# Two batches through one correlation, and the gate as columns of the output projection

**Profile.** The page is one execution under the profiler, slowest core; times in us unless marked ns, Lnnn a source line. Parts: engine busy times, 40 slices in busy tenths (PEclk is TensorE's granted clock), DMA queues, the critical chain, the costliest instruction groups (busy, mean ns, idle before and its releaser), DMA issues.

```text
span 448.9 us, 7288 instructions
## 1 busy us (share of the span) xinstructions
PE 376.0 (84%) x2526; PEld 274.4 (61%) x2526; DVE 263.6 (59%) x661; ACT 181.5 (40%) x381; POOL 159.2 (35%) x145
## 2 busy tenths in 40 slices
PE   0899998999799799798979867815999999999805
PEld 0646765566456565455525834614999999999604
DVE  3558664479984369966999768584222222222265
ACT  1324565435443335231321252421655666666303
POOL 3204354325232212105410411105466666665400
PEclk9999999999999999996999659855999999999958
DMA  8910000000000057000009142021222222222197
GB/s 243 391 47 1 1 1 1 1 0 2 1 1 1 1 143 233 0 1 1 0 4 324 50 140 95 0 94 60 71 95 94 96 95 95 89 89 72 58 294 280
DMA packets 23349, 36.68 MB, mean 82 GB/s; under 512 B 7345, under 2 KB 16433, under 8 KB 22929
## 3 DMA queue, kind: packets, MB, share of 16 engines
q1 hardware_dynamic: 17184, 23.76, 15.6%
q0 software_dynamic: 3952, 10.37, 7.6%
q10 hardware_dynamic: 2176, 2.10, 1.4%
HBM read 26.91 MB, written 9.31 MB: 81 GB/s over the span
## 4 chain that ended last, share of the span: by engine, by line
PE 55%; DVE 23%; issue 8%; DMA 5%; POOL 4%; ACT 2%; SPq 2%; DVEq 0%; POOLq 0%; ACTq 0%
PE ps L1273 18%; PE ps L1521 12%; PE ps L1533 11%; PE ps L1376 5%; DMA cols<-in_L_conv_bv_dram 2%; POOL tiles L496 2%; PE ps L1501 2%; PE ps L1491 2%; DVE top_of L836 2%; DMA tiles<-expert_rows_dram 2%; PE ps L1655 1%; PE ps L1480 1%; POOL l L490 1%; DVE work L875 1%; DVE u_h L849 1%
## 5 line engine op out<-in xcount | busy, mean ns | idle before, releaser
L1521 PE MATMUL ps<-late 128*128 128x128 f32 x468 | 78.4, 281 | 0.0
L1521 PEld LDWEIGHTS ps<-late 128*128 128x128 f32 x468 | 74.9, 197 | 5.7
L496 POOL TENSOR_TENSOR tiles<-tiles 128x512 f16<-128x512 f32 x32 | 38.3, 1218 | 87.0 <-ACT tiles L669 87.0
L1533 PE MATMUL ps<-l,late 128*128 x234 | 69.1, 381 | 0.0
L1152 DVE TENSOR_TENSOR late<-ps,qk 128x256 f32<-128x256 f32 x39 | 16.5, 424 | 79.5 <-PE ps L1533 79.5
L727 ACT ACTIVATE late<-ps,b_sb 128x128 f32<-128x128 f32 x117 | 34.4, 365 | 46.8 <-PE ps L1521 46.8
L1376 PE MATMUL ps<-u_h,tiles 128*128 128x256 f16 x256 | 46.2, 279 | 6.4 <-DVE u_l L850 6.4
L544 POOL DMA_INDIRECT expert_rows_dram<-late,idx x39 | 38.4, 985 | 32.0 <-DVE late L1152 32.0
L540 POOL DMA_INDIRECT late<-token_rows_dram,idx x39 | 37.9, 971 | 29.6 <-DVE idx L1114 18.1
L1273 PE MATMUL ps<-l 128*128 128x512 f16 x192 | 44.2, 380 | 0.7 <-DVE l L753 0.7
L719 ACT ACTIVATE late<-l 128x768 f32 x39 | 32.8, 843 | 13.4 <-issue 13.4
(11 more groups left out here) (305 smaller groups left out, 695.2 us busy)
## 6 DMA issues: line engine op xcount, KB each, us to landing
l<-in_L_ffn_W_dram SPq DMA_DIRECT2D x16, 384.0 KB, 5.7
l<-in_x_dram SPq DMA_DIRECT2D x4, 512.0 KB, 8.4
token_rows_dram<-val SPq DMA_DIRECT2D x2, 1024.0 KB, 4.0
tiles<-expert_rows_dram SPq DMA_DIRECT2D x8, 256.0 KB, 4.9
work<-expert_rows_dram SPq DMA_DIRECT2D x8, 256.0 KB, 7.6
...
```

The costliest lines, as they stand in the source:

```text
L496: PL.tensor_tensor(Pt[1][:, n % 2, s], prob[:, n % 2, s], Pt[0][:, n % 2, s], ALU.subtract).then_inc(p_low, 1)
L1521: last = PE.matmul(psh[s % 2][:, m * P:(m + 1) * P], w1_now[s % 2][:, k * H + m * P:k * H + (m + 1) * P], xT[:, s % 2, k * P:(k + 1) * P], ...
L1533: last = PE.matmul(psy[s % 2], hf[:, s % 3, m * P:(m + 1) * P], weight_out(s, m), start=(m == 0), stop=(m == HC - 1))
```

**Timings so far.**

| what | value |
|---|---|
| median of 3 runs | 450.31 us |
| the profiled execution's own time | 450.71 us |
| its span, first to last instruction | 448.9 us |
| mean granted clock of TensorE | 0.924 |
| TensorE busy | 376.0 us (84%) |
| VectorE busy | 263.6 us (59%) |
| ACT busy | 181.5 us (40%) |
| GpSimd busy | 159.2 us (35%) |

**Reference program.**

```python
Q, K, V = proj(Wq, bq), proj(Wk, bk), proj(Wv, bv)      # of _ln_t(t)
corr = irfft(rfft(Q) * conj(rfft(K)))                   # over the 1024 tokens
w, delays = top_k(corr.mean(axis=-1), k)                # per batch and head
w = softmax(w)
ctx = sum over the k delays of w * (V shifted by the delay)
t = t + ctx @ Wo.T + bo
```

**Change tried.**

- **One correlation for both.** `correlate`, `delays`, `w_fold` and `weight_spectrum` run once, for 16 heads (`BH`). TensorE projects batch 1 in one go ahead of it. `apply_delays` becomes `delay_weights` (once) and products per batch and half, all on VectorE.
- **The gate as columns.** The gate's scores are linear in the tokens up to the norm's scale, so they are computed from the tokens ahead of the attention (`turn_tokens` and `gate` now stand around the correlation and wait for `sums_taken`), and what the attention adds comes out of the output projection: its weights get 8 more columns, the product of `Wo` and the gate's weights (`gate_columns`, at step 13 of the attention loop; the mean `gate_means` at step 11). `t1` has 264 columns, the last 8 for the scores.
- **Fp32.** The inverse transform and the output projection take fp32 operands (one product in place of three of fp16 parts). The splits of Y, of the context and of `Wo` go, with `y_hi`, `cx_hi`, `context_low` and `weigh_imaginary`. The fp32 inverse table is loaded at the start, in place of two fp16 ones. The inverse makes the even frequencies of both channel halves first, then the odd ones.
- **`keep_busy`**: products of 512 columns whose result nobody reads, at six places in TensorE's order: 6 ahead of the correlation's wait, 8 between `T` and `W`, 20 ahead of `inverse(0)`, 14 and 24 around `rank`, 16 after `perm`. Each product takes `qkvW` in fp16.
- Statistics of the tokens have a buffer for each batch; experts are loaded four at once after the attention, and four once batch 0's inverse is taken.

The core of the diff: the ring, the products of the delay weights, VectorE's order, TensorE's parts and order.

```diff
         PHASE2 = len(RING)
-        for args in [("Q0", 2 * NT, "A"), ("D1_0", 2, "V", 1), ("D1_1", 2, "V", 1), ("C0", 2, "V"), ("Q1", 2 * SPLIT, "A"),
-                     ("wgm", 1, "V"), ("T0", 1, "V"), ("W0", 1, "V"), ("Q1", 2 * (NT - SPLIT), "A"), ("I0", 4, "V"), ("C1", 2, "V"),
-                     ("O0", 8, "V"), ("T1", 1, "V"), ("W1", 1, "V"), ("YT0", 4, "A"), ("gate0", 2, "V"), ("I1", 4, "V"), ("O1", 4, "V"),
-                     ("YT1", 1, "A"), ("O1", 4, "V"), ("YT1", 3, "A"), ("gate1", 2, "V"), ("rank", 1, "V"), ("perm", 1, "V")]:
+        for args in [("Q0", 2 * NT, "A"), ("D1_0", 2, "V", 1), ("D1_1", 2, "V", 1), ("Q1", 2 * NT, "A"), ("YT0", 4, "A"), ("YT1", 4, "A"),
+                     ("C", 2, "V"), ("gate0", 2, "V"), ("gate1", 2, "V"), ("T", 1, "V"), ("W", 1, "V"), ("I0", 4, "V"), ("I1", 4, "V"),
+                     ("O0", 8, "V"), ("O1", 8, "V"), ("rank", 1, "V"), ("perm", 1, "V")]:
             ring(*args)
...
-            for e in range(2):
+            for e in range(4):
...
-                expert_load(e)
-            wait_taken(sp, fills("gate0")[1])
-            for e in range(6, 8):
+            wait_taken(sp, FIRST["I0"] + 3)
+            for e in range(4, 8):
...
+            def apply_delays(b, halves=(1, 0)):
+
+                xs = slice(b * HEADS, (b + 1) * HEADS)
+                direct = wh_raw[:, :].rearrange("p (a i x) -> p a i x", i=2, x=BH)[:, :, 0, xs]
+                turned, last_turn = (wh[:, n, :].rearrange("p (a x) -> p a x", x=BH)[:, :, xs] for n in (0, 3))
+
+                def wide(ap, a):
+                    return ap[:, a, :].unsqueeze(3).to_broadcast([P, 2, HEADS, DK])
 
                 def heads(ap):
                     return ap.rearrange("p a (h d) -> p a h d", d=DK)
 
...
+                for half in halves:
+                    a = slice(2 * half, 2 * half + 2)
+                    vr, vi = heads(val[b][:, 0::2, :][:, a, :]), heads(val[b][:, 1::2, :][:, a, :])
+                    yr, yi = heads(Y32[b][:, 0::2, :][:, a, :]), heads(Y32[b][:, 1::2, :][:, a, :])
+                    rr, ii, ri, ir = (heads(t[:, a, :]) for t in (*prod[b], *prod_pool[b]))
+                    V.tensor_tensor(rr, vr, wide(direct, a), ALU.mult)
+                    V.tensor_tensor(ii, vi, wide(turned, a), ALU.mult)
+                    step(V.tensor_tensor(ri, vr, wide(turned, a), ALU.mult))
+                    V.tensor_tensor(yr, rr, ii, ALU.subtract)
+                    step(V.tensor_tensor(ir, vi, wide(last_turn, a), ALU.mult))
+                    V.tensor_tensor(yi, ri, ir, ALU.add).then_inc(y_ready[b], 1)
+
...
             fold_tokens(1)
             xf_low(1)
-            cross_spectrum(0)
+            cross_spectrum(0, (0,))
             x_low(1, 0)
             x_low(1, 1)
-            delays(0)
+            cross_spectrum(0, (1,))
             out_bias_low()
-            f = FIRST["wgm"]
-            full(f)
-            V.tensor_tensor(wg_sb[:, :, :], wg_sb[:, :, :], bank(f)[:, 0:E].unsqueeze(1).to_broadcast([P, CC, E]), ALU.subtract).then_inc(v_taken, 1)
-            w_fold(0)
+            cross_spectrum(1)
+            delays()
+            gate_take(0)
+            gate_take(1)
+            w_fold()
+            delay_weights()
             apply_delays(0)
-            cross_spectrum(1)
-            inverse(0)
-            delays(1)
+            apply_delays(1, (1,))
+            inverse_even(0)
+            apply_delays(1, (0,))
+            inverse_odd(0)
+            inverse_even(1)
+            inverse_odd(1)
             add_attention(0)
-            w_fold(1)
-            for j in range(0, 6):
-                V.bn_stats(tst[:, j, :], t1[:, 0, j, :])
-            apply_delays(1)
-            gate_take(0)
-            token_stats(0, 6)
+            token_stats(0, NT - 1)
             token_shift(0)
-            inverse(1)
+            add_attention(1)
+            token_stats(1, NT - 1)
             gate_order(0)
-            add_attention(1, stats=True)
-            dve.wait_ge(yn_ready, 1)
-            token_stats(1, NT - 1)
             token_shift(1)
-            gate_take(1)
             gate_order(1)
             route()
...
+            def keep_busy(dst, n):
+
+                for _ in range(n):
+                    PE.matmul(dst, qkvW[0][:, 0, 0:P], qkvW[0][:, 0, 0:512], start=True, stop=True)
...
+
+                dst = fill("C")
+                keep_busy(dst, 6)
+                pe.wait_ge(spec_ready, B)
                 for which in range(2):
...
-                    last = PE.matmul(dst[:, j * HEADS:(j + 1) * HEADS], dspace[b][1][0:HEADS, j * P:(j + 1) * P], by_sum[:, :], start=True, stop=True)
+                    last = PE.matmul(dst[:, j * BH:(j + 1) * BH], dspace[1][0:BH, j * P:(j + 1) * P], by_sum[:, :], start=True, stop=True)
                 last.then_inc(filled, 1)
-                wait_taken(pe, FIRST[f"T{b}"])
-                dst = fill(f"W{b}")
+                dst = fill("W")
+                keep_busy(dst, 8)
+                wait_taken(pe, FIRST["T"])
...
+                    if m == 0:
+                        keep_busy(dst, 0 if b else 20)
+                    pe.wait_ge(y_ready[b], 1)
                     for which in range(2):
-                        last = product(dst[:, which * QUARTER:(which + 1) * QUARTER],
-                                       [(hl(Y, S, 4 + 2 * which + k, cs_), tuple(even(t, which, k) for t in inv)) for k in range(2)])
+                        for k in range(2):
+                            last = PE.matmul(dst[:, which * QUARTER:(which + 1) * QUARTER], Y32[b][:, 4 + 2 * which + k, m * P:(m + 1) * P],
+                                             even(inv32, which, k), start=(k == 0), stop=(k == 1))
                     last.then_inc(filled, 1)
...
+            def out_project(b):
+
                 pe.wait_ge(bo_ready, 1)
-                for j in chunks:
-                    if j in (0, NT // 2):
-                        pe.wait_ge(cx_low1, 2 * b + 1 + 2 * j // NT)
-                    product(fill(f"O{b}")[:, 0:C], [(hl(cx, S, k, slice(j * P, (j + 1) * P)), hl(woW, S, k, S)) for k in range(CC)],
-                            [(ones[:, :], t) for t in bo16]).then_inc(filled, 1)
+                for j in range(NT):
+                    if j == 0:
+                        wait_taken(pe, FIRST[f"I{b}"] + 2)
+                        pe.wait_ge(cx_half, b + 1)
+                    if j == NT // 2:
+                        wait_taken(pe, FIRST[f"I{b}"] + 3)
+                    dst = fill(f"O{b}")[:, 0:C + E]
+                    for k in range(CC):
+                        PE.matmul(dst, cx32[b][:, k, j * P:(j + 1) * P], woW[:, k, :], start=(k == 0), stop=False)
+                    for i, row in enumerate(bo16):
+                        last = PE.matmul(dst, ones[:, :], row, start=False, stop=(i == 1))
+                    last.then_inc(filled, 1)
...
+            def gate_columns():
+
+                wait_taken(pe, FIRST["wgm"])
+                dst = fill("woWg")
+                for m in range(CC):
+                    for o in range(CC):
+                        PE.matmul(dst[:, m * E:(m + 1) * E], raw(7, o)[:, m * P:(m + 1) * P], wg_sb[:, o, :], start=(o == 0), stop=(o == CC - 1))
+                for o in range(CC):
+                    last = PE.matmul(dst[0:1, CC * E:(CC + 1) * E], bo_col[:, o:o + 1], wg_sb[:, o, :], start=(o == 0), stop=(o == CC - 1))
                 last.then_inc(filled, 1)
...
             project(0)
             spectra(1, 0)
             spectra(1, 1)
-            correlate(0)
-            project(1, range(SPLIT))
-
-            pe.wait_ge(consts_made, 2)
-            pe.wait_ge(ffn_in, 64)
-            dst = fill("wgm")
-            for k in range(CC):
-                last = PE.matmul(dst[:, 0:E], mean_of_all[:, :], wg_sb[:, k, :], start=(k == 0), stop=(k == CC - 1))
-            last.then_inc(filled, 1)
-            weight_spectrum(0)
-            project(1, range(SPLIT, NT))
+            project(1)
+            for b in range(B):
+                for k in range(4):
+                    turn_tokens(b, k)
+            correlate()
+            for b in range(B):
+                for half in range(2):
+                    gate(b, half)
+            weight_spectrum()
             inverse(0)
-            correlate(1)
+            inverse(1)
             out_project(0)
-            weight_spectrum(1)
-            for k in range(4):
-                turn_tokens(0, k)
-            gate(0, 0)
-            gate(0, 1)
-            inverse(1)
-            out_project(1, range(4))
-            turn_tokens(1, 0)
-            out_project(1, range(4, NT))
-            for k in range(1, 4):
-                turn_tokens(1, k)
-            gate(1, 0)
-            gate(1, 1)
-
+            out_project(1)
+
+            pe.wait_ge(ffn_in, 48)
+            dst = fill("rank")
+            keep_busy(dst, 14)
             pe.wait_ge(choice_ready, 1)
-            dst = fill("rank")
```

(4 more changed lines are left out.)

353 lines of the change are left out of this document (163 added, 190 removed).

**After the run.** Run time went down by 1.1%.

The changed kernel takes 445.86 us (median of 4 runs, 444.15 to 447.94) against 450.75 of the kernel before (449.87 to 451.54), a ratio of 0.989 [0.985, 0.994].

The account below looks back on a forecast made before the run. The stage from 185 to 293 us was taken as bound by a chain of waits, not one full engine. Savings of 8.0 us up to the route and 2.5 at the loop gave span 438.4, median 439.8, range 436.5 to 446.5.

Parts of the forecast that it names:

- Attention stage, projection of batch 1, cross spectrum, correlation: Chain up to the correlation's end: attention +0.9 us, projection from 187.35, 17.5 us long, correlation 5.35, ending at 216.0.
- 7.0 to 8.9 us; I take 7.5, since the first of them still run at full clock: Both batches' gate products under VectorE's 7.05 us peak search: TensorE reaches the weights at 223.5, half a microsecond late.
- Transposed weights 2.0: TensorE's transposing of the weights after peak search and gate: 2.0 us, to 225.5.
- Delay weights and products, TensorE gapless: After the weight spectrum: batch 0's products complete at 239.85, then TensorE without a gap through inverse and output projection to 277.9.
- its rival: VectorE late: delay-weight products at 2.92 us, not 1.22; gain gone, 448 to 452 us; 8%.
- two rows 0.11 each and the 0.2 us around them, 1.3 a chunk: Output projection, 264 columns in fp32 plus two bias rows: 1.3 us a chunk against 1.06 before, sixteen 20.8.
- To the route: From the output projection's end to the route: no transposes or gate left there, route at 285.0, 8.0 us saved so far.
- Routing: From the route to the permutation products' end, with fillers ahead: 0.6 us earlier to 0.5 later, taken as 0.
- Loop start: Start of the expert loop, running hot behind sixteen more fillers: taken −2.5 us, bounds 0 and −2.6.
- The rival of the cold loop: Clock falls before the expert loop and fillers don't lift it in time or delay it: 442.3 to 445 us; 20%.
- Slower: TensorE at half clock through the fp32 inverse and output projection: all of it costs 38 us more, 478; 8%.
- The rule on transposes: Transposes before the correlation don't count as busy, clock falls: correlation 10.7 us instead of 5.35, time 445.2; 3 in 100.

Follow-up runs that it names:

- gates_out: Changed kernel with each of the four half-gates replaced by 7 fillers and one product: 440.91 us, ratio 0.977 to the kernel before.
- bias128: Changed kernel with the output projection's two half-precision bias products given 128 rows in place of 1: 441.51 us, ratio 0.978 to the kernel before.
- noloop: Changed kernel without the 14, 24 and 16 fillers ahead of the rank products, permutation and expert loop: 448.44 us, ratio 0.991 to the kernel before.
- nofill: Changed kernel with all filler products gone, nothing else changed: 449.18 us, ratio 0.995 to the kernel before.
- split_b: Changed kernel with batch 0's gate ahead of the correlation and 14 fillers behind batch 1's: 443.74 us, ratio 0.984 to the kernel before.
- best1: Changed kernel with the changes of bias128 and split_b together: 441.22 us, ratio 0.975 to the kernel before.
- again: Changed kernel run once more, unaltered, as base of the other runs: 446.11 us, ratio 0.988 to the kernel before.

**Why the prediction was wrong, step by step.**

It named the right mechanism of the change and the right terms; three terms were mis-sized, and together they are half the gain that was forecast. All against the profiled execution.

- *Attention stage, projection of batch 1, cross spectrum, correlation:* 23.55 us from the projection's start to the correlation's, forecast 23.3; 17.66 for 17.5; 5.33 for 5.35. Right.
- *"7.0 to 8.9 us; I take 7.5, since the first of them still run at full clock":* **failed.** 9.73 us. The range was twice the 4.45 of the earlier trace rows, which had itself a stretch at full clock in it. Here batch 0's 32 records take 3.6 us at full clock and batch 1's 32 take 6.1, most of them at half. The 2.2 us go straight into the chain, as VectorE's 7.05 were right.
- *"Transposed weights 2.0":* **failed**, 3.52. The same clock. I had carried the low clock to the eight fillers behind T (3.4 forecast, 3.52 measured) and forgotten T itself, which stands between the two. *gates_out* shows that the three belong together, 6.05 us at W. With the gate's 2.2 it is a single step that failed: the low clock was priced at the fillers alone, and not in the products between its fall and its return.
- *Delay weights and products, TensorE gapless:* W to the first output projection 28.5 us, forecast 28.2. Inverse 17.4 for 17.25. VectorE was in time, and its rival did not come about: the products take the forecast 0.6 to 0.7 us per 512 columns. (That GpSimd's absence is why stays inferred, as it was in the prediction; no run puts it back.)
- *"two rows 0.11 each and the 0.2 us around them, 1.3 a chunk":* **failed.** 1.41: going over to the one-row products costs 0.1 us (two rows take 0.33, not 0.22) and coming back 0.2 (1.09, not 0.89); the sum had only the second. All sixteen take 22.4 us where 20.8 were forecast, 1.6 more. That the change to and fro, 4.6 us in *bias128*, can be saved was in no rival at all.
- *To the route:* 6.8 us from the last projection for 7.1. Right. *Routing:* 8.8. Right.
- *Loop start:* −2.0 for −2.5. *noloop* shows that the fillers bring it: nearly right. The rival of the cold loop did not come about.
- *Slower:* the fall did come just ahead of the fp32 stage, as its argument had it, but the clock was back at 236.7, behind the eight fillers and under W, ahead of the inverse. In *nofill* it stayed at half until 243.3, into the inverse, and that cost 1.4 us.
- *The rule on transposes* (the Trainium skill, "TensorE: Matmul & The Clock Gate", Part 4: they do not count as busy in the same way): 32 transposes lie ahead of the correlation, and with the six fillers behind them it ran at clock 1.00. But *nofill* speaks for the rule. There nothing lies behind the 32 transposes but 2.5 us without work, and the clock falls to half at 209.2, with the correlation's first product; in the kernel before, the correlation stood behind 2.4 us without work too (185.05 to 187.41), with half-precision products ahead of them, and ran hot, 1.89 us. *split_b*'s fall came 2.9 us into the narrow products that follow the transposes directly, where it is 4.4 us without them. Against it stand the prediction's own rows, where the clock rises under transposes alone, and *best1*, with the order of *split_b* and no such fall. So the rule stays open; the six fillers, which the forecast took only as something to be hidden, held off the price of this rival: 1.7 us at the correlation in *nofill*.

The terms that failed are 2.2 + 1.5 + 1.6; with the loop's 0.5 and small ones of 0.4 they make 6.3 us. The profiled execution's span is 7.7 us over the forecast 438.4: those 6.3, 2.5 of its late start (projection at 189.83, forecast 187.35), less 1.0 behind the loop (26.3 us from the loop's last group to the end, 27.3 before; *again* has 27.2, so this is scatter too). The median, with starts of every kind, is 6.1 off. That it still lies under the range's end of 446.5 is luck: that end was put there for a cold loop and for the transposes, and neither came about. What did come about, a clock at half from the gate to W, it had priced only at the fillers and at half a microsecond of the gate.
